# Second layer's q, k and v as three float32r products of halves, weights split on the chip, and three moves in the first layer

### What is the reference?

```python
# first layer (head width 16), c = the sequence's condition row
mod = c @ ada_w.T + ada_b                    # shifts, scales, gates
h = rmsnorm(x, norm1_w) * (1 + sc) + sh
q, k, v = split(h @ qkv_w.T)                 # 256 -> 3 x 256
q, k = rope3d(rmsnorm(q)), rope3d(rmsnorm(k))
x = x + g * (softmax(q k.T / 4) v @ proj_w.T + proj_b)
h2 = rmsnorm(x, norm2_w) * (1 + sc2) + sh2
x = x + g2 * ((silu(h2 @ w1.T) * (h2 @ w3.T)) @ w2.T)

# second layer (head width 64)
mod = silu(c) @ W_mod + b_mod
h = layernorm(x) * (1 + sc) + sh
q, k, v = split(h @ W_qkv)                   # 256 -> 3 x 1024
x = x + g * (softmax(q k.T / 8) v @ W_out + b_out)
h2 = layernorm(x) * (1 + sc2) + sh2
x = x + g2 * (gelu(h2 @ W1 + b1) @ W2 + b2)
```

### What was edited?

The second layer's q, k and v products are no longer plain float32. The weights (`w_raw`, a new name for the same 3072 columns) and the tokens h are each split into high, the value as float32r, and low, the float32r rest; each product becomes high x high, low weight x high token, and high weight x low token, summed in the same PSUM bank. ScalarE copies the high weights and VectorE subtracts them in place, in twelve pieces of 512 elements per partition during passes 7 and 8; `w_low` lies where `w_raw` lay, `w_high` and `hx` where tensors lay that only the first layer uses (`era` allocates both sets at the same addresses). VectorE rounds the tokens of each pass (`high_tokens`), GpSimd subtracts (`low_tokens`).

In the first layer, the squares of the two token tiles get a buffer each (`sq[:, t, :]`), and ScalarE no longer waits between them for VectorE's sums; the transposes of the second norm (`h2T`) go from slot 7 to slot 6, ahead of the down projection, and ScalarE's modulation of them from slot 7 to slot 6. The tile array `qk` becomes two arrays, `qk_even` and `qk_odd`; the helpers that use it change in name only and are left out below.

```diff
-        wqkv = [sb("wqkv0", [P, FT, 768]), sb("wqkv1", [P, FT, 3072])]
+        def era(*tensors):
+            with ExitStack() as stack_:
+                return [stack_.enter_context(nc.sbuf_tensor(name, shape, dt)) for name, shape, dt in tensors]
...
-        wmod = [wqkv[1][:, L, :].rearrange("p (k n) -> p k n", k=FT) for L in range(2)]
...
-        qk = sb("qk", [P, 8, 3, NTOK], F32R)
-        qfull = sb("qfull", [P, TT, HEADS, 16])
+        qk_odd = sb("qk_odd", [P, 4, 3, NTOK], F32R)
...
-        sq = t1[:, 1, :]
...
+        w_raw, w_first, cs, sq, qfull, m2, hss, hr, hn, qk_even = era(
+            ("w_raw", [P, FT, 3072], F32), ("w_first", [P, FT, 768], F32), ("cs", [P, NB * TT, 2, 2, 16], F32), ("sq", [P, TT, 512], F32),
+            ("qfull", [P, TT, HEADS, 16], F32), ("m2", [P, 2, HEADS, 12], F32),
+            ("hss", [P, TT, 32], F32), ("hr", [P, TT, 32], F32), ("hn", [P, TT, 32], F32), ("qk_even", [P, 4, 3, NTOK], F32R))
+        w_low, w_high, hx = era(("w_low", [P, FT, 3072], F32R), ("w_high", [P, FT, 3072], F32R), ("hx", [P, 2, 2, FT, NTOK], F32R))
+        wqkv = [w_first, w_raw]
+        wmod = [w_raw[:, L, :].rearrange("p (k n) -> p k n", k=FT) for L in range(2)]
...
+        pieces = [("u", 0), ("v", 0, 0), ("v", 0, 1), ("u", 1), ("u", 2), ("u", 3), ("u", 4), ("v", 1, 0), ("v", 1, 1), ("u", 5), ("u", 6), ("u", 7)]
+        piece_at = {(NB - 1, 0): [0], (NB - 1, 1): [1], (NB - 1, 2): [2], (NB - 1, 3): [3], (NB - 1, 4): [4], (NB - 1, 5): [5], (NB - 1, 6): [6],
+                    (NB - 1, 7): [7, 8], (NB, 0): [9], (NB, 1): [10], (NB, 2): [11]}
+        def piece(w, i):
+            what, *at = pieces[i]
+            if what == "u":
+                return w[:, :, 0:2048].rearrange("p k (q c) -> p k q c", q=2)[:, :, :, at[0] * P:(at[0] + 1) * P]
+            return w[:, at[1], 2048 + 512 * at[0]:2560 + 512 * at[0]]
...
             def unit_qk(n, u):
-                pe.wait_ge(wqkv_in[1], 16)
-                pe.wait_ge(h_ok.sem, h_ok.at(n, 2))
+                if n == NB:
+                    pe.wait_ge(wl_ok, pieces.index(("u", u)) + 1)
+                pe.wait_ge(hl_ok.sem, hl_ok.at(n, 1))
                 bank, full = claim(pe, "q1", n, u)
                 for q in range(2):
                     c = q * 1024 + u * P
                     for k in range(FT):
-                        ins = mm(bank[:, q * NTOK:(q + 1) * NTOK], wqkv[1][:, k, c:c + P], h[:, n % 2, k, :], start=(k == 0), stop=(k == FT - 1))
+                        for j, (w, x) in enumerate([(w_high, 0), (w_low, 0), (w_high, 1)]):
+                            ins = mm(bank[:, q * NTOK:(q + 1) * NTOK], w[:, k, c:c + P], hx[:, n % 2, x, k, :], start=(k + j == 0), stop=(k + j == FT + 1))
...
             def values(n, i):
-                pe.wait_ge(h_ok.sem, h_ok.at(n, 2))
+                if n < NB:
+                    pe.wait_ge(h_ok.sem, h_ok.at(n, 2))
+                else:
+                    pe.wait_ge(hl_ok.sem, hl_ok.at(n, 1))
+                if n == NB:
+                    pe.wait_ge(wl_ok, pieces.index(("v", i // 2, 1)) + 1)
                 bank, full = claim(pe, "v", n, i)
                 if n < NB:
                     for t in range(TT):
@@ -354,7 +381,8 @@
                 else:
                     t, c = i % 2, 2048 + 512 * (i // 2)
                     for k in range(FT):
-                        ins = mm(bank[:, :], h[:, n % 2, k, t * P:(t + 1) * P], wqkv[1][:, k, c:c + 512], start=(k == 0), stop=(k == FT - 1))
+                        for j, (w, x) in enumerate([(w_high, 0), (w_low, 0), (w_high, 1)]):
+                            ins = mm(bank[:, :], hx[:, n % 2, x, k, t * P:(t + 1) * P], w[:, k, c:c + 512], start=(k + j == 0), stop=(k + j == FT + 1))
...
                     if u == 6:
                         for m in first(e):
                             maxima_T(m, 0)
+                        for m in first(b):
+                            turned("h2T", m, xn2, xn2_ok)
                         for m in first(d):
                             down_first(m)
                     if u == 7:
                         for m in first(b):
-                            turned("h2T", m, xn2, xn2_ok)
                             hidden(m, 0)
                             hidden(m, 1)
...
+            def low_tokens(n):
+                pool.wait_ge(hh_ok.sem, hh_ok.at(n, 1))
+                g.tensor_tensor(hx[:, n % 2, 1, :, :], h[:, n % 2, :, :], hx[:, n % 2, 0, :, :].bitcast(F32), ALU.subtract).then_inc(hl_ok.sem, 1)
...
                         for m in passes(b):
                             add_projected(m)
+                        for m in second(e):
+                            low_tokens(m)
+                        for m in passes(b):
                             spread2(m)
...
             def raw_heads(n, t):
                 bank = filled(act, "qk", n, t)
-                act.wait_ge(hss_ok.sem, hss_ok.at(n, t))
-                act.wait_ge(a_ok.sem, a_ok.at(n - 4, 2))
-                a.activation(sq[:, :], bank[:, :], ACT.Square, scale=0.25).then_inc(sq_ok.sem, 1)
+                act.wait_ge(hss_ok.sem, hss_ok.at(n - 1, t + 1))
+                a.activation(sq[:, t, :], bank[:, :], ACT.Square, scale=0.25).then_inc(sq_ok.sem, 1)
                 act.wait_ge(qf_ok.sem, qf_ok.at(n - 1, t + 1))
                 a.copy(qraw[:, t, :], bank[:, :]).then_inc(qraw_ok.sem, 1)
...
+            def high_weights(i):
+                act.wait_ge(wqkv_in[1], 16)
+                a.copy(piece(w_high, i), piece(w_raw, i)).then_inc(wh_ok, 1)
...
                     if u == 6:
                         for m in first(e):
                             keep_maxima(m, 0)
+                        for m in first(b):
+                            modulated(m, "h2T", h2, h2_ok, 4)
                     if u == 7:
                         for m in first(b):
-                            modulated(m, "h2T", h2, h2_ok, 4)
                             gate(m, 0)
                     if u == 7:
                         for m in second(b):
                             for i in range(4):
                                 gelu(m, i)
+                    for i in piece_at.get((n, u), []):
+                        high_weights(i)
...
+            def low_weights(i):
+                dve.wait_ge(wh_ok, i + 1)
+                v.tensor_tensor(piece(w_low, i), piece(w_raw, i), piece(w_high, i).bitcast(F32), ALU.subtract).then_inc(wl_ok, 1)
+            def high_tokens(n):
+                dve.wait_ge(h_ok.sem, h_ok.at(n, 2))
+                v.tensor_copy(hx[:, n % 2, 0, :, :], h[:, n % 2, :, :]).then_inc(hh_ok.sem, 1)
             def head_sums(n, t):
                 dve.wait_ge(sq_ok.sem, sq_ok.at(n, t + 1))
                 dve.wait_ge(hr_ok.sem, hr_ok.at(n - 1, t + 1))
-                v.tensor_reduce(hss[:, t, :], sq[:, :].rearrange("p (h d) -> p h d", d=16), AX.X, ALU.add).then_inc(hss_ok.sem, 1)
+                v.tensor_reduce(hss[:, t, :], sq[:, t, :].rearrange("p (h d) -> p h d", d=16), AX.X, ALU.add).then_inc(hss_ok.sem, 1)
...
                     if u == 4:
+                        for m in second(e):
+                            high_tokens(m)
                         for m in passes(b):
                             norm2_stats(m)
...
+                    for i in piece_at.get((n, u), []):
+                        low_weights(i)
```

More of the change, by code:

```diff
@@ L112, in build @@
         vz = sb("vz", [P, 2, TT, HEADS, 32])
-        m2 = sb("m2", [P, 2, HEADS, 12])
         hact = sb("hact", [P, 8, NTOK])
@@ L126, in build @@
         dg = sb("dg", [P, TT, D])
-        cs = sb("cs", [P, NB * TT, 2, 2, 16])
         ident = sb("ident", [P, P])
@@ L136, in build @@
         rinv = sb("rinv", [P, NTOK])
-        hss = sb("hss", [P, TT, 32])
-        hr = sb("hr", [P, TT, 32])
-        hn = sb("hn", [P, TT, 32])
         mhalf = sb("mhalf", [P, 32])
@@ L187, in build @@
         av_full, o_ok = count("av_full", 2, 8), count("o_ok", 2, 8)
+        wh_ok, wl_ok, hh_ok, hl_ok = sem("wh_ok"), sem("wl_ok"), count("hh_ok", 0, 1), count("hl_ok", 0, 1)
         pj_full, dn_full, hid_full = count("pj_full", 0, 1), count("dn_full", 0, 1), count("hid_full", 0, 1)
@@ L242, in bank_of, with heads_tile @@
             return T[turn_of[name][0]]
+        def heads_tile(n, i):
+            return (qk_even, qk_odd)[n % 2][:, i, :, :]
         def tile_of(n, hd):
-            return slice(32 * (hd % 4), 32 * (hd % 4) + 32), 4 * (n % 2) + hd // 4
+            return slice(32 * (hd % 4), 32 * (hd % 4) + 32), heads_tile(n, hd // 4)
+        pieces = [("u", 0), ("v", 0, 0), ("v", 0, 1), ("u", 1), ("u", 2), ("u", 3), ("u", 4), ("v", 1, 0), ("v", 1, 1), ("u", 5), ("u", 6), ("u", 7)]
[6 more added lines that the diff above has]
+            return w[:, at[1], 2048 + 512 * at[0]:2560 + 512 * at[0]]
         def unit_tiles(u):
@@ L367, in scores @@
                             r, tile = tile_of(n, 4 * j + i)
```

(10 more changed lines are left out.)

### Where does the old version spend its time?

How to read it: one execution, slowest core, us unless ns; L and a number is a source line. 1 busy time by engine, 2 the same in 40 slices (tenths; PEclk the granted TensorE clock), 3 DMA queues, 4 the chain that set the end, 5 groups by cost and what they waited for, 6 DMA issues and landing times.

```text
span 998.5 us, 17349 instructions
## 1 busy us (share of the span) xinstructions
PE 899.0 (90%) x6512; PEld 667.5 (67%) x6512; DVE 592.4 (59%) x1441; ACT 436.6 (44%) x1166; POOL 130.3 (13%) x129
## 2 busy tenths in 40 slices
PE   4737889999898999899899999999999999999896
PEld 1325556767676776576686787787777877877675
DVE  4775786867767642466556466565665665655610
ACT  2215434343344334344345544646556446465421
POOL 1221221211122110010100101001110010010101
PEclk8868889999999999899999999999999999999999
DMA  8140000000000000000001101001000000010100
GB/s 305 63 174 2 12 2 1 17 2 17 17 2 17 1 17 1 16 1 2 16 1 43 64 1 34 1 1 33 1 28 6 1 32 2 1 32 1 32 1 32
DMA packets 12546, 25.74 MB, mean 26 GB/s; under 512 B 2040, under 2 KB 7184, under 8 KB 11952
## 3 DMA queue, kind: packets, MB, share of 16 engines
q1 hardware_dynamic: 12464, 24.63, 7.3%
HBM read 22.46 MB, written 2.16 MB: 25 GB/s over the span
## 4 chain that ended last, share of the span: by engine, by line
PE 77%; DVE 8%; issue 7%; ACT 6%; POOLq 0%; POOL 0%; DVEq 0%
PE T L470 13%; PE T L321 9%; PE V L424 6%; PE T L344 6%; PE R L487 6%; PE R L453 6%; PE T L333 5%; PE T L478 4%; PE T L357 4%; PE T L302 3%; PE V L407 2%; ACT pt L806 2%; PE R L412 2%; PE T L294 2%; PE R L470 2%
## 5 line engine op out<-in xcount | busy, mean ns | idle before, releaser
L470 PE MATMUL T<-h,ffn 128*128 128x256 f32 x576 | 137.5, 393 | 14.9 <-issue 11.6
L470 PEld LDWEIGHTS T<-h,ffn 128*128 128x128 f32 x576 | 111.7, 197 | 33.1 <-issue 16.9
L806 ACT ACTIVATE pt<-T,negb 128x256 f32<-128x256 f32 x256 | 118.1, 477 | 31.0 <-DVE negb L1052 30.9
L321 PE MATMUL T<-h,wqkv 128*128 128x256 f32 x512 | 122.2, 382 | 1.9 <-ACT pt L806 1.9
L1074 DVE TENSOR_TENSOR qk<-T,qk 128x512 fp32r<-128x512 f32 x64 | 44.3, 692 | 128.7 <-ACT qk L773 128.7
L818 ACT COPY osb<-V 128x256 f32<-128x256 f32 x80 | 30.0, 375 | 199.0 <-PE V L424 179.8
L1049 DVE TENSOR_REDUCE negm<-T 128x2 f32<-128x512 f32 x128 | 82.2, 683 | 42.9 <-PE T L333 42.9
L321 PEld LDWEIGHTS T<-h,wqkv 128*128 128x128 f32 x512 | 92.7, 191 | 12.4 <-issue 2.1
L796 ACT ACTIVATE pt<-T 128x512 f32<-128x512 f32 x128 | 66.1, 603 | 74.4 <-PE T L391 74.4
L1043 DVE TENSOR_REDUCE nm<-T 128x2 f32<-128x512 f32 x128 | 79.0, 681 | 29.1 <-PE T L368 24.5
L1061 DVE TENSOR_SCALAR pt<-pt,rinv 128x256 f32<-128x256 f32 x256 | 88.9, 410 | 2.2
(11 more groups left out here) (133 smaller groups left out, 1307.6 us busy)
## 6 DMA issues: line engine op xcount, KB each, us to landing
g<-gates SPq DMA_DIRECT2D x24, 256.0 KB, 3.3
wqkv<-in_W_qkv SPq DMA_DIRECT2D x1, 3072.0 KB, 10.1
X<-in_x SPq DMA_DIRECT2D x8, 256.0 KB, 10.3
ffn<-in_W SPq DMA_DIRECT2D x2, 1024.0 KB, 6.0
out<-X SPq DMA_DIRECT2D x8, 256.0 KB, 2.4
wqkv<-in_adaT SPq DMA_DIRECT2D x2, 768.0 KB, 6.1
wqkv<-in_W_mod SPq DMA_DIRECT2D x2, 768.0 KB, 9.0
wo<-in_W_out SPq DMA_DIRECT2D x1, 1024.0 KB, 12.3
```

Source lines behind the costliest of these rows:

```text
L321: ins = mm(bank[:, q * NTOK:(q + 1) * NTOK], wqkv[1][:, k, c:c + P], h[:, n % 2, k, :], start=(k == 0), stop=(k == FT - 1))
L470: ins = mm(bank[:, j * NTOK:(j + 1) * NTOK], ws[:, k, c:c + P], h2[:, k, :], start=(k == 0), stop=(k == FT - 1))
L806: ins = a.activation(weight(n, 2 * u + hh)[:, c], bank[:, c], ACT.Exp, bias=negb[:, u % 2, hh, t:t + 1], scale=SCALE[1], accum_out=rsum[:, ...
```

### How long did it take before?

| | before |
|---|---|
| time, median of 3 runs (lowest to highest) | 1002.21 us (1000.89 to 1002.72) |
| time of the profiled execution | 1000.28 us |
| its span | 998.5 us |
| TensorE busy | 899.0 us (90%) |
| TensorE weight loads busy | 667.5 us |
| VectorE busy | 592.4 us (59%) |
| ScalarE busy | 436.6 us (44%) |
| GpSimd busy | 130.3 us (13%) |
| mean granted TensorE clock | 0.962 of full speed |
| TensorE busy, 600 to 900 us | 99.4 to 99.7% |
| TensorE busy, 125 to 375 us | 91 to 93% |

### What happened to the run time?

Change in run time: -3.5%.

The changed kernel takes 966.6 us (median of 4 runs, 965.63 to 967.79), the kernel before 1001.55 us beside it. The ratio is 0.9647, 95% interval 0.9628 to 0.9667: about 35 us faster. The forecast was 963 us. The profiled execution took 967.79 us.

The account below looks back on a forecast made before the run. TensorE was taken to set the pace where the second layer's q, k and v are made; 1002 - 37 (products) + 10 (new waits) - 12 (first layer) = 963 us, range 942 to 990.

Parts of the forecast that it names:

- the new products: Second layer's q, k and v as float32r products: 37 us saved on TensorE, 10 us given back as waits.
- The price of a float32r product: Second layer's q, k, v on TensorE: a full-height product estimated at 0.115 us for 256 columns, about 0.215 us at 512.
- A unit's q and k: Second layer, TensorE: a unit's q/k products go from 1.72 to 1.38 us, saving 0.34 us in each of 64 units, 22 us.
- a group of four values: Second layer, TensorE: four value products go from 3.53 to 2.58 us, saving 0.95 us in each of 16 groups, 15 us.
- a loop between ScalarE and VectorE: Second layer, reciprocal to reciprocal, 6.85 us: 0.6 us of new wait in each of a pass's two value slots, 10 us.
- Splitting beside TensorE: Token splits (VectorE 0.7, GpSimd about 1.4 us a pass) and one-time weight splits (ScalarE 12 x 0.6, VectorE 12 x 0.7) run beside TensorE.
- The first layer: Second square buffer and earlier turn of the second norm return about 1.5 us in each of 8 passes, 12 us.
- The strongest way to the other side: Weight loads unhidden, products 0.17 us (0.28 at 512 columns): q/k lose 20, values gain 3, first layer gives 12; 1007 us.

### Why was the prediction right, and which of its steps were not?

The prediction named 963 us, with 942 to 990 as the range; the time was 966.6 us. The total came out right by luck: the new products were given 18 us too much (27 net, 9.0 measured on top of the rest), the first layer 15 us too little (12, measured 26.7), and the two nearly cancelled. The main cause of the gain is not the new products. With only the first layer's two moves (a second buffer for the squares; the second norm's transposes and their modulation one slot earlier), and the second layer's products left plain float32, the kernel took 975.6 us against 1002.32 us: 26.7 us. The three-product form of q, k and v with its splits gave 9.0 us on top, 6.4 us alone.

1. **The price of a float32r product: nearly right.** The prediction said 0.115 us at 256 columns and 0.215 at 512, the weight load hidden. The starts in the trace give 0.12 and 0.23 us. The Trainium skill, page "TensorE: Matmul & The Clock Gate", section "Wait — 56ns, not 53.3ns?", states columns over 2.4 GHz plus about 2.5 ns, which would be an estimated 109 and 216 ns here; the trace shows some 10 to 15 ns more, and the measurement decides. A unit's q and k save 0.30 us (0.34 forecast), a group of four values 0.67 us (0.95 forecast; this is slot 5's 8.54 to 7.57 us with the norm's wait gone, less the 0.30 of q and k). The forecast's 0.95 us came from a price of 0.215 instead of 0.23 us and from 3.53 us for the old group, which takes 3.43 us where transposes instead of scores follow it. That is 64 x 0.30 + 16 x 0.67 = 30 us of TensorE's work instead of 37.

2. **What of it reaches the end: too much was counted.** The prediction let a loop between ScalarE and VectorE of 6.85 us take back 0.6 us in each of the two slots of a pass with values, 10 us in all. The 6.85 us were misread: they are the short one of two uneven distances between reciprocals (10.74 and 6.85 us), and against slots of about 6.9 us they would have given no wait at all, so the 0.6 us had no working behind it. In slot 0 its size came out right: 0.97 us saved, 0.37 kept. There the scores wait for VectorE's low half of q and k, and VectorE stood 3.21 us for ScalarE's cast, which comes behind the exponentials and, in this slot, behind a table load of ScalarE (1.28 us). In slot 5 the whole saving of 0.97 us was lost, at a place that the prediction did not look at: TensorE's transposes of the second norm wait for VectorE, which stood 1.80 us for ScalarE's cast, then subtracted (0.69 us) and gated (0.68 us) before it scaled the norm. That slot took 9.06 us before and 9.07 after. Slots 1 and 7 gave another 0.29 us back. A pass keeps 1.87 of 3.74 us; over eight passes 15 us are kept and 15 lost, not 10. The traces agree: from the first projection of the second layer to the end of the run the changed kernel takes 485.6 us, the kernel with only the first layer's changes 500.4, 14.8 us more. With the scaling ahead of those two operations the kernel took 949.33 us, 17.3 less, of which 7.4 lie at the end of the run. With only the value products returned to plain float32 it took 964.31 us: their saving is lost entirely. VectorE's order is the cause in slot 5, and the Trainium skill, page "TensorE: Matmul & The Clock Gate", agrees in its section "Architectural detail: the array is 16× 32×32, not 1× 128×128", which calls ScalarE and VectorE strict first-in first-out.

3. **Splitting beside TensorE: right in the passes, not at the entry.** With the splits made but unused a second-layer pass took 66.37 us, as without them, so the tokens' split is free. That whole kernel took 977.49 us against 975.6 without splits, 2 to 3 us by the ratios, at the edge of the noise. The prediction put the split of the weights beside TensorE, at nothing; but the entry of the second layer costs more: the changed kernel starts its first projection there at 480.36 us, the one with only the first layer's changes at 473.26, 7.1 us earlier. Of these, 2.0 us stand already before the first weight is split (a down projection at 169.47 against 167.48 us; why is open). In the next stretch, 330 to 480 us, TensorE waits 13.7 us instead of 8.1, most of it at the scores for VectorE's low half of q and k (7.7 instead of 4.0), and is granted 0.94 instead of 0.99. With the splits made but unused the delay is 5.0 us, so the larger part goes with the splits and the waits for them. So of the 14.8 us that the products gain behind it 7.7 are left in the profiled executions (966.0 against 973.7 us of span), beside 9.0 us by the medians.

4. **The first layer: mis-sized by more than half.** The prediction took about 1.5 us in each of eight passes, 12 us; it was 26.7. With only the two moves the first projection of the second layer started 28.8 us earlier (473.26 against 502.05). A regular pass gave 2.70 us, 44.70 to 42.00. There TensorE stood 1.47 us for ScalarE, which had stood 5.03 us until VectorE had summed the first square, and 1.16 us between the second norm's transposes and the hidden products, where ScalarE's modulation runs; both waits were in the trace before, and both went whole. With the transposes and their modulation put back the pass took 43.15 us, so they carry 1.15 us and the second buffer the other 1.55. The last two second norms of the layer, where the second layer's work has begun, gave much more: TensorE had stood 4.60 and 2.76 us there, and the hidden products behind had taken 6.05 and 5.38 us at a granted clock of 0.61 and 0.68, instead of 3.61 us; together 11.6 us, all gone in the changed kernel. With the transposes put back the two waits returned (5.31 and 3.05 us, the products behind them again at 0.58 and 0.68), and the kernel took 982.5 us instead of 966.6. So the step that failed was to spread the 20.1 and 10.4 us of waits as one even amount, about half of what a regular pass gave: 10.4 us were five waits of 1.16 us and one of 4.60, and the slow products behind the long ones were not counted. That these were slow because TensorE had stood just before is what the order of the rows suggests; no run held all else fixed.

5. **The strongest way to the other side did not come.** It had weight loads unhidden and 0.17 us a product, 1007 us; the trace shows 0.12 us.

### What carries over to other kernels?

When the pacing engine gets cheaper work, go slot by slot and ask which other engine finishes last in that slot: a saving that is large in one slot (here 0.97 us) can end there to the last hundredth, because an operation stands late in a neighbour's fixed order behind another wait. Look in that order for an operation whose inputs are long ready and put it into the idle time; one such move here was worth 17 us with the three-product form and 11 us without it, more than the form itself (9.0 us), though a good part of both came at the end of the run. The saving of the products rose with it from 9.0 to 15.1 us. And a wait that returns in every pass, with a new buffer or other work to cover it, should be counted whole, not halved, and pass by pass: a total over six waits hid one that was four times as long as the others, with slow products behind it.

### What did the runs show of the hardware?

A stream of float32r products at full height (128 rows) went out at 0.12 us for 256 columns although each has a weight load of its own (192 ns each in the page): the loads lay under the products. Two 64-row products side by side cost 0.15 us a pair by their starts, so a full-height product is cheaper than the pair. The granted clock fell behind long waits: over the sixteen hidden products that followed waits of 5.31 and 3.05 us it was 0.58 and 0.68 of full speed, a mix of its two levels of 1.2 and 2.4 GHz, and they took 6.16 and 5.38 us; the same sixteen products with no wait ahead took 3.61 us at 1.00. Between kernels whose passes were equal, the changed one was granted 0.91 from 376 to 476 us and the one with plain float32 values 0.97, and the changed one started its first second-layer projection 3.4 us later (480.36 against 476.96 us), though 1.3 us of that stood already at 169 us. A table load of ScalarE took 1.28 us, in a slot in which TensorE waited for ScalarE's work.
